# Scores and output products side by side on TensorE, two transpose banks, scores three slots behind the projections, fewer warming matmuls

**Trace summary.** How to read it: one execution, slowest core, us unless ns; L and a number is a source line. 1 busy time by engine, 2 the same in 40 slices (tenths; PEclk the granted TensorE clock), 3 DMA queues, 4 the chain that set the end, 5 groups by cost and what they waited for, 6 DMA issues and landing times.

```text
span 444.5 us, 13598 instructions; the slowest of 8 cores (440.3 to 444.5 us)
## 1 busy us (share of the span) xinstructions
PE 426.8 (96%) x4846; PEld 361.5 (81%) x4846; DVE 359.3 (81%) x819; ACT 296.5 (67%) x1251; POOL 302.8 (68%) x581
## 2 busy tenths in 40 slices
PE   8879999999999999999999999999999999999965
PEld 8767888888888888888888888888888888777754
DVE  1999888888898888888888888888788888766652
ACT  4214767767776776777677767766766776677771
POOL 4924877777777787777767777777777686666650
PEclk9999999999999999999999999999999999999996
DMA  6436567657666657567656766666665554555551
GB/s 166 119 87 133 129 157 168 179 131 195 160 166 175 170 153 185 141 159 184 175 124 183 182 173 145 165 169 169 157 174 156 160 133 120 138 146 147 149 150 73
DMA packets 106997, 68.28 MB, mean 154 GB/s; under 512 B 73905, under 2 KB 90546, under 8 KB 106930
## 3 DMA queue, kind: packets, MB, share of 16 engines
q1 hardware_dynamic: 106930, 67.41, 59.5%
HBM read 17.04 MB, written 16.78 MB: 76 GB/s over the span
## 4 chain that ended last, share of the span: by engine, by line
PE 83%; DVE 8%; POOL 3%; ACT 2%; DMA 1%; SPq 1%; issue 1%; POOLq 0%; DVEq 0%
PE o_bank L508 15%; PE s_banks L483 13%; PE t_bank L495 12%; PE vru_banks L469 10%; PE qk_bank L458 6%; PE qk_bank L459 6%; PE qk_bank L460 6%; PE vru_banks L471 6%; PE vru_banks L470 6%; POOL attn L247 3%; DVE vr L347 3%; PE t_bank L446 2%; ACT attn L289 2%; DVE xsum L339 1%; DVE qk L331 1%; DMA out<-o_sb 1%
## 5 line engine op out<-in xcount | busy, mean ns | idle before, releaser
L247 POOL TENSOR_SCALAR attn<-attn,row_inv,unary 128x128 f32<-128x128 f32 x504 | 219.9, 451 | 116.6 <-DVE row_inv L366 116.0
L289 ACT ACTIVATE attn<-s_banks,neg_max 128x128 f32<-128x128 f32 x472 | 169.0, 383 | 55.6 <-DVE neg_max L360 55.6
L283 ACT COPY attn_t<-t_bank 128x512 f32<-128x512 f32 x128 | 75.8, 592 | 60.9 <-PE t_bank L495 60.1
L289 ACT ACTIVATION_READ_ACCUMULATOR attn<-s_banks,neg_max 128x1 f32 x472 | 104.0, 220 | 0.0
L347 DVE TENSOR_TENSOR vr<-vru_banks,bvru 128x512 f32<-128x512 f32 x120 | 82.2, 685 | 13.4 <-PE vru_banks L471 13.4
L236 POOL TENSOR_TENSOR x_lo<-x_in,x_hi 128x512 fp32r<-128x512 f32 x64 | 81.8, 1283 | 13.7 <-ACT x_hi L279 13.7
L331 DVE TENSOR_TENSOR qk<-qk_bank,offset 128x512 f32<-128x512 f32 x128 | 87.6, 684 | 1.7 <-PE qk_bank L460 1.5
L360 DVE TENSOR_REDUCE neg_max<-s_banks 128x4 f32<-128x512 f32 x118 | 75.9, 684 | 14.7 <-PE s_banks L483 14.7
L495 PE MATMUL t_bank<-ident,attn 128*128 128x128 f32 x512 | 78.8, 277 | 7.8 <-POOL attn L247 3.7
L469 PE MATMUL vru_banks<-wvru_hi,x_lo 128*128 128x258 f32 x240 | 79.9, 333 | 4.8 <-DVE u_logit L353 4.7
L495 PEld LDWEIGHTS t_bank<-ident,attn 128*128 128x128 f32 x512 | 62.3, 142 | 26.5 <-POOL attn L247 8.7
(11 more groups left out here) (58 smaller groups left out, 420.1 us busy)
## 6 DMA issues: line engine op xcount, KB each, us to landing
x_in<-x SPq DMA_DIRECT2D x64, 256.0 KB, 3.3
qk<-qk SPq DMA_DIRECT2D x128, 128.0 KB, 3.2
v<-vr SPq DMA_DIRECT2D x256, 64.0 KB, 2.4
out<-o_sb SPq DMA_DIRECT2D x64, 256.0 KB, 3.3
wvru<-w_vru SPq DMA_DIRECT2D x1, 129.0 KB, 2.5
wqk<-w_qk SPq DMA_DIRECT2D x1, 128.0 KB, 5.4
b_row<-b_vru SPq DMA_DIRECT2D x1, 1.0 KB
bqk<-b_qk SPq DMA_DIRECT2D x1, 2.0 KB, 5.5
```

What stands on the lines that cost most here:

```text
L247: last = nc.gpsimd.tensor_scalar(attn[:, c % ATTN_RING, g, b, :], attn[:, c % ATTN_RING, g, b, :], row_inv[:, c % 2, g, b:b + 1], unary[:, ...
L289: last = nc.scalar.activation(attn[:, c % ATTN_RING, g, b, :], score_banks(c)[:, g * BANK + b * N:g * BANK + (b + 1) * N], ACT.Exp, bias=n ...
```

**Timings so far.**

| | before |
|---|---|
| time, median of 3 runs | 447.79 us (447.35 to 448.78) |
| the profiled execution's own time | 446.27 us |
| its span, slowest core | 444.5 us (cores 440.3 to 444.5) |
| PE busy | 426.8 us, 96% |
| DVE / ACT / POOL busy | 359.3 (81%) / 296.5 (67%) / 302.8 us (68%) |
| share of PE in the chain that ended last | 83% |

**Computes.**

```python
unary = inputs @ unary_w.T + unary_b                       # 2 heads
unary_weight = softmax(unary, axis=1).reshape(bs * n_head, -1, 1)
query = (inputs @ wq_w.T + wq_b).reshape(bs * n_head, -1, dph)   # the same for key, value
mu_query = query - query.mean(axis=1, keepdims=True)             # the same for key
pair_weight = softmax(einsum('bnd,bmd->bnm', mu_query, mu_key) / sqrt(dph), axis=2)
output = ((unary_weight + pair_weight) @ value).reshape(bs, -1, attn_dim)
output = output + inputs @ res_w.T + res_b
```

**Change tried.** TensorE's order in a slot was scores, values 0, query projection, transposes 0, output products, values 1, key projection, transposes 1. It becomes scores, output products, values 0, query projection, transposes 0, values 1, key projection, transposes 1. Scores, transposes and output products each belong to one group earlier (`s - 3`, `s - 4`, `s - 5`), so there is one slot more at the end. The two transpose blocks write two banks; the second is shared with the three span steps, whose bank is gone. Some rings grow. VectorE's order follows. In the head there are 11 and then 2 warming matmuls in place of 22, the loads are issued in another order, and for groups 3, 5 and 7 alone ScalarE takes the sums of `x` over the tokens in place of VectorE.

```diff
@@ -63,7 +63,7 @@
         def sem(name):
             return ctx.enter_context(nc.semaphore(name))
 
-        X_RING, SPLIT_RING, VR_RING, QK_RING, V_RING, ATTN_RING, OUT_RING = 6, SPAN + 3, SPAN + 6, 3, 4, 4, 2
+        X_RING, SPLIT_RING, VR_RING, QK_RING, V_RING, ATTN_RING, ROW_RING, OUT_RING = 6, SPAN + 3, SPAN + 6, 4, 4, 4, 4, 3
 
 
         ident = sb("ident", [128, 128])
...
@@ -140,12 +139,17 @@
         u_inv_ready, u_soft_ready = sem("u_inv_ready"), sem("u_soft_ready")
         unary_turned, unary_copied = sem("unary_turned"), sem("unary_copied")
+        second_bank = t_banks[:, BANK:2 * BANK]
+        logits_turned = second_bank[0:SPAN_BS, 0:NH * F].rearrange("p (h n) -> p h n", h=NH)
+        means = second_bank[:, 0:2 * NH * SPAN_BS].rearrange("p (w n) -> p w n", w=2)
+        weights_turned = second_bank[:, 0:NH * SPAN_BS].rearrange("p (g b) -> p g b", g=NH)
+
         DMA = 16
         CONSTANTS = 5
-        WARM = 22
+        WARM, WARM_ON = 11, 2
         SHARED = 2
         FIRST = -SPAN - 1
-        LAST = GROUPS + 4
+        LAST = GROUPS + 5
         def span(t):
             return t // SPAN + 1
...
@@ -168,6 +172,14 @@
         def shared(c):
 
             return c >= GROUPS - SHARED
+
+        def on_scalar(u):
+
+            return u in (3, 5, 7)
+
+        def scalar_sums(u):
+
+            return sum(on_scalar(w) for w in range(u + 1))
 
         def late(c):
...
@@ -191,17 +203,17 @@
                                      vr[half(g), t % VR_RING, h, :, :]).then_inc(v_crossed[t % V_RING], DMA)
 
             sp.dma_start(wvru[:, :], w_vru).then_inc(wvru_loaded, DMA)
+            load(0)
             sp.dma_start(b_row[:, :], b_vru.unsqueeze(0)).then_inc(b_row_loaded, DMA)
-            for t in range(0, 3):
+            load(1)
+            sp.dma_start(wqk[:, :, :], w_qk).then_inc(wqk_loaded, DMA)
+            load(2)
+            sp.dma_start(bqk[:, :, :], b_qk).then_inc(bqk_loaded, DMA)
+            for t in range(3, X_RING):
                 load(t)
-            sp.dma_start(wqk[:, :, :], w_qk).then_inc(wqk_loaded, DMA)
-            load(3)
-            sp.dma_start(bqk[:, :, :], b_qk).then_inc(bqk_loaded, DMA)
-            for t in range(4, X_RING):
-                load(t)
 
             for s in range(FIRST, LAST + 1):
-                e, ahead = s - 5, s + SPAN + X_RING
+                e, ahead = s - 6, s + SPAN + X_RING
                 if exists(e):
 
                     sp.wait_ge(o_copied, e + 1)
...
@@ -278,25 +291,37 @@
                 act.wait_ge(x_loaded[a % X_RING], DMA * (a // X_RING + 1))
                 nc.scalar.copy(x_hi[:, a % SPLIT_RING, :, :], x_in[:, a % X_RING, :, :]).then_inc(hi_ready, 1)
 
+            def sums(u):
+
+                for b in range(GROUP):
+                    for g in range(NH):
+                        at = u % SPAN * GROUP + b
+                        last = nc.scalar.activation(attn[:, u // 2 % ATTN_RING, g, b, 0:FH],
+                                                    x_in[:, u % X_RING, b, g * FH:(g + 1) * FH], ACT.Copy,
+                                                    accum_out=xsum[:, u // SPAN % 2, g, at:at + 1])
+                last.then_inc(xsum_share_ready, 1)
+
             def attn_t_copy(d, pair):
                 act.wait_ge(attn_t_ready, 2 * d + pair + 1)
                 nc.scalar.copy(attn_t[:, d % 2, 2 * pair:2 * pair + 2, :, :].rearrange("p b g n -> p (b g n)"),
-                               t_bank[:, :]).then_inc(attn_t_copied, 1)
+                               t_banks[:, pair * BANK:(pair + 1) * BANK]).then_inc(attn_t_copied, 1)
 
             def exponentials(c, g):
                 act.wait_ge(max_ready, 2 * c + g + 1)
                 for b in range(GROUP):
                     last = nc.scalar.activation(
                         attn[:, c % ATTN_RING, g, b, :], score_banks(c)[:, g * BANK + b * N:g * BANK + (b + 1) * N], ACT.Exp,
-                        bias=neg_max[:, c % 2, g, b:b + 1], scale=1.0, accum_out=row_sum[:, c % 2, g, b:b + 1])
+                        bias=neg_max[:, c % 2, g, b:b + 1], scale=1.0, accum_out=row_sum[:, c % ROW_RING, g, b:b + 1])
                 last.then_inc(exp_done, 1)
 
             for s in range(FIRST, LAST):
-                a, c, t = s + SPAN + 1, s - 2, s - 3
+                a, c, t = s + SPAN + 1, s - 3, s - 4
                 if exists(t - 1):
                     attn_t_copy(t - 1, 1)
                 if exists(a):
                     high_part(a)
+                    if on_scalar(a):
+                        sums(a)
                 if s == FIRST + 2:
                     act.wait_ge(wqk_loaded, DMA)
                     nc.scalar.mul(wqk[:, QUERY, :], wqk[:, QUERY, :], INV_SQRT).then_inc(wq_scaled, 1)
...
@@ -304,16 +329,16 @@
                     nc.scalar.copy(wqk_hi[:, :, :], wqk[:, :, :]).then_inc(wqk_hi_ready, 1)
                 if exists(c):
                     exponentials(c, 0)
-                if exists(t):
-                    attn_t_copy(t, 0)
-                if exists(c):
-                    exponentials(c, 1)
                 if s % SPAN == 0 and exists(s):
                     act.wait_ge(u_max_ready, span(s))
                     for h in range(NH):
-                        nc.scalar.activation(u_exp[:, h, :], span_bank[0:SPAN_BS, h * F:(h + 1) * F], ACT.Exp,
+                        nc.scalar.activation(u_exp[:, h, :], logits_turned[:, h, :], ACT.Exp,
                                              bias=u_neg_max[:, h:h + 1], scale=1.0,
                                              accum_out=u_sum[:, h:h + 1]).then_inc(u_exp_done, 1)
+                if exists(c):
+                    exponentials(c, 1)
+                if exists(t):
+                    attn_t_copy(t, 0)
 
         @block.vector
         def _(dve):
...
@@ -386,67 +411,68 @@
                     ALU.add).then_inc(o_copied, 1)
 
             for s in range(FIRST, LAST):
-                u, c, d = s + SPAN, s - 2, s - 4
+                u, c, d = s + SPAN, s - 3, s - 5
                 j = s % SPAN
+                if exists(c):
+                    maxima(c)
+                if exists(c - 1) and shared(c - 1):
+                    weights(c - 1, 1)
+                if exists(d):
+                    output(d)
                 if exists(u):
-                    sums(u)
+                    values(u, 0)
...
@@ -488,13 +514,25 @@
                 shares = max(0, d - (GROUPS - SHARED) + 1)
                 pe.wait_ge(attn_ready, 2 * d + 2 - shares)
                 wait(pe, attn_share_ready, shares)
-                wait(pe, attn_t_copied, 2 * d + pair)
+                wait(pe, attn_t_copied, 2 * d + pair - 1)
                 for b in range(2):
                     for g in range(NH):
-                        at = (b * NH + g) * N
-                        last = nc.tensor.transpose(t_bank[:, at:at + N], attn[:, d % ATTN_RING, g, 2 * pair + b, :],
+                        at = pair * BANK + (b * NH + g) * N
+                        last = nc.tensor.transpose(t_banks[:, at:at + N], attn[:, d % ATTN_RING, g, 2 * pair + b, :],
                                                    ident[:, :])
                 last.then_inc(attn_t_ready, 1)
+
+            def second_bank_read(s):
+
+                if not exists(s):
+                    pe.wait_ge(unary_copied, GROUPS // SPAN)
+                elif s % SPAN == 0:
+                    pe.wait_ge(u_max_ready, span(s))
+                    pe.wait_ge(u_exp_done, 2 * span(s))
+                elif s % SPAN == SPAN - 1 and exists(s + 1):
+                    pe.wait_ge(offset_ready, span(s + 1))
+                else:
+                    pe.wait_ge(unary_copied, span(s))
 
             def weighted(d):
                 pe.wait_ge(v_crossed[d % V_RING], NH * NH * DMA * (d // V_RING + 1))
...
@@ -511,53 +549,62 @@
                                 start=True, stop=True)
                 last.then_inc(o_ready, 1)
 
-            for s in range(FIRST, LAST):
-                u, c, t, d = s + SPAN, s - 2, s - 3, s - 4
+            for s in range(FIRST, GROUPS + 3):
+                u, c, t, d = s + SPAN, s - 3, s - 4, s - 5
                 j = s % SPAN
                 if exists(c):
                     scores(c)
+                if exists(d):
+                    weighted(d)
                 if exists(u):
                     values(u, 0)
+                if exists(s):
+                    project(s, QUERY)
+                if s == -1:
+                    pe.wait_ge(constants_ready, CONSTANTS)
+                if j == SPAN - 1 and exists(u):
+
+                    pe.wait_ge(xsum_ready, u + 1 - scalar_sums(u))
+                    wait(pe, xsum_share_ready, scalar_sums(u))
+                    wait(pe, attn_t_copied, 2 * t)
+                    for which in (QUERY, KEY):
+                        last = nc.tensor.matmul(
+                            means[:, which, :],
+                            w_mean[:, which, :, :].rearrange("p r d -> p (r d)"),
```

(120 more changed lines are left out.)

**Forecast.** TensorE, never waiting in a steady slot, was taken as the bound. Savings of 8.4 us in the slots and 3 in the head, less 2 at the end, made 9.4 us: 438.4 us, range 432 to 446.

**Effect.** Faster: a run takes 2.5% less time than it did.

The changed kernel takes 437.88 us (median) against 447.35 us for the kernel before (five runs; the three taken first gave 447.79): a ratio of 0.9748, interval 0.9705 to 0.979. Two of its five runs, 464.29 and 478.71 us, had the cores of one die or of both at a clearly lower clock and are left out of the ratio; the other three took 435.5, 435.62 and 437.88 us. The profiled execution is the one of 435.5 us.

The account below looks back on a forecast made before the run.

Parts of the forecast that it names:

- One exit, 0.11 us, goes for certain.: TensorE's steady slot: leaving the half-array products happens once instead of twice, saving 0.11 us a slot.
- Whether the passage from row halves to column halves costs as much as an entry I can't read: TensorE's slot, scores to output products: if this passage is free, up to 0.17 us more a slot goes.
- I take 0.14 us a slot over some 60 slots: 8.4 us.: TensorE's slots: fewer passages into and out of half-array products save 0.14 us each, 8.4 us in all.
- I take 2 us there and 1 us for the sums that ScalarE takes over.: Head: 13 warming matmuls instead of 22 save 2 us, and moving sums to ScalarE saves 1 us.
- the extra slot costs about 2 us more than the work it takes out of the fuller slots.: End: one more slot without projections, paced by waits on exponentials and weights, costs about 2 us net.
- The strongest way to the other side, a wait of 0.25 us a slot for a copy or an eviction, 452 us.: Steady slots: later output products and closer VectorE evictions add 0.25 us waits, giving 452 us; slower had chance 0.09.

**Why the prediction was right.**

The prediction was 438.4 us, 432 to 446, from 8.4 us in the slots, 3 in the head and -2 at the end. The kernel took 437.88 us. **The main cause is that TensorE passes less often between products on its whole array and products on half of it, since the two half-array blocks of a slot, scores and output products, now stand side by side.** With the first value projections put back between the two blocks and nothing else changed in TensorE's order, the kernel took 444.74 us; slots 8 to 55 took 309.88 us in place of 301.75, 0.17 us a slot, with no new wait, and the last eight slots, where there are no value projections to come between, took the same time (39.92 and 39.91 us). The cause was forecast rightly; that the sum came out within 1 us was in part luck, as two terms were off by some 3 us in opposite directions.

- *"One exit, 0.11 us, goes for certain."* It went, but another passage that the prediction overlooked came in its place. The first projection behind the scores took 0.23 us to the next start; the output products now stand there. But a projection now stands behind the transposes, and it takes 0.20 us to the next start, not 0.12, although both use the whole array. On the way out 0.11 - 0.08 = 0.03 us are saved, and what leaving the half array itself costs is not told apart from that.
- *"Whether the passage from row halves to column halves costs as much as an entry I can't read."* No cost shows: scores take 1.09 us and output products 1.08 in either order, and the weight loads of the products lost their 0.17 us of idle. The entry that goes is worth 0.12 us (transposes 0.53 to 0.41), most of the gain. It hangs on the half arrays and not on a change from fp32r to fp32: transposes and output products are both fp32, and a projection ahead of transposes takes 0.23 us, as ahead of another projection. 0.03 + 0.12 = 0.15 us a slot; measured were 0.16, forecast 0.14. The Trainium skill, in TensorEngine Tiling (Array Packing), section Key Properties, says that changing the tiling mode drains TensorE. The traces fit this on the way into either half, at 0.09 to 0.12 us (on the way out, 0.08 of the 0.11 us is lost behind whole-array transposes too); between 64 rows and 64 columns they show no cost.
- *"I take 0.14 us a slot over some 60 slots: 8.4 us."* The stages from slot 0 to 63 gave 8.44 us, but by luck. Slots 8 to 55 gave 5.41 us (0.11 each), since each span of eight gave back 0.4 us: most of it is the scores' wait of 0.30 us for ScalarE once a span. Slots 56 to 63 gave only 0.35: they stood at 5.34 us before and at 5.32 after, now with a 0.42 us wait of the key projection for VectorE. Slots 0 to 7 gave 2.68 us, and hardly by the passages: in the changed kernel with the output products put back behind the transposes they are 3.25 us shorter than before, and with the value projections between the blocks they lose only 0.62. One group's scores, transposes and products (about 3.1 us of TensorE) moved out of them to the end.
- *"I take 2 us there and 1 us for the sums that ScalarE takes over."* The first query projection starts 1.86 us earlier, and with the old head put back the kernel's median span was 2.2 us longer; 3 was somewhat too much. Sums and warming were not tried apart.
- *"the extra slot costs about 2 us more than the work it takes out of the fuller slots."* This step failed. On cores where TensorE kept its full pace the part behind the last key projection grew from 20.5 to 21.9 us, by 1.4, although it took one more group's output products and transposes (TensorE busy 14.6 us there, 11.7 before): half of the added work went into time in which TensorE had idled. The slots that the work came out of gave 2.68 us, so the exchange won about 1.3 us where -2 was forecast, and made up for what the slots from 8 on gave less. In the medians the end grew by 0.13 us only, because the granted clock fell there on five of eight cores before (0.85 to 0.92) and on three after (0.89 or 0.90); why on fewer stays open.
- *The strongest way to the other side, a wait of 0.25 us a slot for a copy or an eviction, 452 us.* It was real and the rest of the change is what keeps it out. With the products put beside the scores in the kernel before, and nothing else, the scores waited 0.30 us on ScalarE and the kernel took 452.69 us. With ScalarE's copy also moved behind the exponentials it took 457.9, VectorE waiting 14.4 us for stores out of two output buffers; with a third buffer 445.96. There the slots 8 to 55 were as short as in the change (300.34 us), but the first eight slots, the last eight and the tail took 10.01 us more than in the change. Which of lag, second bank and orders brings how much of that was not taken apart; for slots 56 to 63 the trace shows a wait of 0.5 us a slot for the one bank, which is nearly all of the 3.88 us that they took more.

So the gain has one source and several conditions: the passages give it, and the copy's place, the third output buffer, and the bank with the lag keep it from being handed back. Lag, bank and orders without the side-by-side placing took 0.66 us off slots 8 to 55; off slots 0 to 7 they took 3.25.

**What to carry to other kernels.**

On an engine that never waits, look at what stands beside what: list start-to-start times of the same instruction behind each kind of neighbour, and put the odd shapes together. Before moving a block within a slot, follow its output to every other engine's queue and to the depth of the buffers behind it: moving the output step 2 us earlier turned a store that just landed in time into stalls worth 12 us. Judge such a change by stages, since an end that gets worse can hide a middle that got better, and compare cores at the same granted clock, since a median over cores can hide 1.4 us.

**What was not expected of the hardware.**

- Passing from products on 64 rows to products on 64 columns showed no cost (1.09 and 1.08 us for the two blocks in either order), while entering either from the whole array took 0.09 to 0.12 us, and a projection behind either took 0.10 to 0.11 us longer than behind another projection.
- A projection behind fp32 transposes took 0.20 us to the next start, against 0.12 behind another projection, though both use the whole array. Entering the transposes from a projection cost nothing (0.23 us, as between projections).
- On three of eight cores of the changed kernel's profiled execution the part behind the last key projection took 23.3 to 23.4 us, on the other five 21.9. The first three had a mean clock of 0.994 or 0.995, the others 1.0. On one of the three the granted clock was 1.00 up to 425.18 us, then 0.54 to 426.9 and 0.52 from 427.0 to 428.8 us, near the lower of its two levels (about 1.2 of 2.4 GHz), and 1.00 again while the last output products ran (428.9 to 430.3 us). Before it fell TensorE had idled 1.38 and then 0.77 us. The 32 output products, 1.15 us at full clock, took 1.88. The idle time alone doesn't explain it: on another core TensorE idled 1.38 and 0.78 us at the same places, its clock stayed at 1.00, and the same products took 1.15 us. Rows of the first core:

```profile
423.34 1.07 PE L521 MATMUL t_banks<-ident,attn 128*128 128x128 f32 x8 [1.38 <-issue]
425.18 1.88 PE L546 MATMUL o_bank<-v,attn_t 128*64 128x64 f32 x32 [0.77 <-ACT attn_t L306]
426.99 1.93 PE L521 MATMUL t_banks<-ident,attn 128*128 128x128 f32 x8
428.87 1.40 PE L546 MATMUL o_bank<-v,attn_t 128*64 128x64 f32 x32
```
